# A graph network on one core: TensorE fetches 14 instead of 6 of every 125 columns of neighbour rows

### What is the reference?

```python
# first pass, once
h = concat([x[dst], x[src] - x[dst]]);  m = h @ W.T + b
m = leaky(batchnorm(m), 0.3)                       # statistics over all edges
x = layernorm(x + segment_sum(m, dst) / max(count, 1))
# three times
xs = x @ Ws;  xd = x @ Wd
e = leaky((xs * a_s).sum(-1)[src] + (xd * a_d).sum(-1)[dst], 0.2)
alpha = segment_softmax(e, dst)
x = segment_sum(xs[src] * alpha, dst) + b          # relu after the first two
```

### What was edited?

Of every 125 columns TensorE now fetches 14. Six matrices are still made by comparing ("compared"). Eight more ("marked") are made in the first pass: SyncE fills each matrix in DRAM with zeros, and GpSimd then writes the 128 ones of a column by one indirect scatter of single bytes (0x38, which is 1.0 in fp8). The byte offsets are prepared by VectorE at the start: turn, id and partition, in one 32-bit number. In a layer GpSimd gathers 111 columns per turn, TensorE picks 14 (3, 3, 3, 3 and 2 per slot), and the loads of the matrices go by `SOURCE`. `steps`, `step_i` and the zeros for the fills lie in `T3`'s space, which is unused then.

```diff
-BY_PE = (2, 1, 1, 1, 1)
+COMPARED = (2, 1, 1, 1, 1)
+MARKED = (1, 2, 2, 2, 1)
+BY_PE = tuple(a + m for a, m in zip(COMPARED, MARKED))
...
+        hot_m = [dram(f"hot_m{m}", (ITER, (1 << COLUMN_BITS) // 4)) for m in range(NM)]
...
+        marked_columns = [t[:, 0:P * 2 * HB // 4]\
+            .rearrange("c (p n) -> c p n", p=P) for t in hot_m]
+        marked_bytes = [t.bitcast(u8).rearrange("c (n a) -> (c n) a", a=1) for t in hot_m]
...
             def conv_turn(it, last):
...
                     held(msgs_stored, 16 * (c + 1))
                     sp.sem_inc(z_free, 1)
-                    for _ in range(BY_PE[b]):
+                    for _ in range(MARKED[b]):
+                        sp.dma_start(marked_columns[m][bass.ds(it, 1), :, :].rearrange("a p n -> p (a n)")
+                                     .rearrange("p (h n) -> p h n", h=2),
+                                     blank[:, None, :].to_broadcast([P, 2, HB // 4])).then_inc(blanked, 16)
+                        m += 1
+                    for _ in range(COMPARED[b]):
                         for h in range(2):
...
                 def turn(it, last):
-                    for n in range(NPE):
+                    for n, (way, m) in enumerate(SOURCE):
                         for h in range(2):
                             held(hot_free[h], (L * ITER + it) * NPE + n + 1)
-                            sp.dma_start((ein, z)[h][:, 0:HB // 4],
-                                         hot[bass.ds(2 * (it * NPE + n) + h, 1), :, :].rearrange("a p n -> (a p) n"))\
-                                .then_inc(hot_loaded[h], 16)
-                        if n == 3 and not last:
+                            if way == "compared":
+                                column = hot[bass.ds(2 * (it * NC + m) + h, 1), :, :].rearrange("a p n -> (a p) n")
+                            else:
+                                column = marked_columns[m][bass.ds(it, 1), :, h * (HB // 4):(h + 1) * (HB // 4)]\
+                                    .rearrange("a p n -> (a p) n")
+                            sp.dma_start((ein, z)[h][:, 0:HB // 4], column).then_inc(hot_loaded[h], 16)
+                        if n == NPE - 3 and not last:
                             load_alphas(it + 1)
...
-            def edge_turn(gathered, K0, it, by_pe=(0,) * SLOTS):
+            def edge_turn(gathered, K0, it, by_pe=(0,) * SLOTS, settled=False):
                 for b in range(SLOTS):
+                    if settled and b == 2:
+                        pool.wait_ge(marked, 16 * NM * (it - 1))
+                        pool.sem_inc(ring_used, 1)
...
-            with pool.Fori(1, ITER) as it:
-                edge_turn(conv_gathered, 0, it)
+            def mark_columns(it):
+                pool.wait_ge(blanked, 16 * NM * (it + 1))
+                pool.sem_inc(pool_turn, 1)
+                pool.wait_ge(marks_ready, it + 1)
+                pool.sem_inc(pool_turn, 1)
+                for m in range(NM):
+                    scatter(marked_bytes[m], mark_ring[:, m:m + 1], mark[:, :].bitcast(u8)[:, 0:1]).then_inc(marked, 16)
+
+            edge_turn(conv_gathered, 0, 1)
+            mark_columns(0)
+            with pool.Fori(2, ITER) as it:
+                edge_turn(conv_gathered, 0, it, settled=True)
+                mark_columns(it - 1)
+            pool.wait_ge(marked, 16 * NM * (ITER - 1))
+            pool.sem_inc(ring_used, 1)
+            mark_columns(ITER - 1)
...
                 for n in range(NPE):
                     g = (L * ITER + it) * NPE + n
-                    pe.wait_ge(pe_taken, g + 1)
+                    pe.wait_ge(pe_taken, g + 1 + (n < NPE % 3))
...
+                    if b == SLOTS - 1:
+                        dve.wait_ge(ring_used, it + 1)
+                        dve.sem_inc(dve_turn, 1)
+                        v.tensor_copy(mark_ring[:, :].bitcast(i16), mark_ids[:, bass.ds(it, 1), :].rearrange("p a m -> p (a m)")
+                                      .bitcast(i16)).then_inc(marks_ready, 1)
```

More of the change, by code:

```diff
@@ L48 @@
 ONE_STEP = J * 16
-BY_PE = (2, 1, 1, 1, 1)
+COMPARED = (2, 1, 1, 1, 1)
+MARKED = (1, 2, 2, 2, 1)
+BY_PE = tuple(a + m for a, m in zip(COMPARED, MARKED))
 PE_COLS = [(b, J - 1 - i) for b in range(SLOTS) for i in range(BY_PE[b])]
 NPE = len(PE_COLS)
+SOURCE = [("compared", sum(COMPARED[:b]) + i) if i < COMPARED[b] else ("marked", sum(MARKED[:b]) + i - COMPARED[b])
+          for b in range(SLOTS) for i in range(BY_PE[b])]
+NC, NM = sum(COMPARED), sum(MARKED)
+COLUMN_BITS = 21
+ONES_BITS = float(np.array([0x38383838], np.uint32).view(np.float32)[0])
 TW = C + 2
@@ L58, in build @@
     f32, i32, bf16 = mybir.dt.float32, mybir.dt.int32, mybir.dt.bfloat16
-    i16, f8 = mybir.dt.int16, mybir.dt.float8e4
+    i16, f8, u8 = mybir.dt.int16, mybir.dt.float8e4, mybir.dt.uint8
     ALU, ACT, AX = mybir.AluOpType, mybir.ActivationFunctionType, mybir.AxisListType.X
@@ L81, in build @@
         msgs = dram("msgs", (CHUNKS, P, C * J))
-        hot_ids = dram("hot_ids", (ITER * NPE, P), i32)
-        hot = dram("hot", (ITER * NPE * 2, P, HB // 4))
+        hot_ids = dram("hot_ids", (ITER * NC, P), i32)
+        hot = dram("hot", (ITER * NC * 2, P, HB // 4))
+        hot_m = [dram(f"hot_m{m}", (ITER, (1 << COLUMN_BITS) // 4)) for m in range(NM)]
         src_ids = sb("src_ids", [P, EPP + JI], i16)
@@ L89, in build @@
         mask = sb("mask", [P, J])
+        mark_ids = sb("mark_ids", [P, ITER, NM], i32)
+        mark_ring = sb("mark_ring", [P, NM], i32)
+        mark = sb("mark", [P, 1])
+        lane = sb("lane", [P, 1], i32)
         feats_pad = sb("feats_pad", [P, (NPP + GN) * C])
@@ L152, in build @@
         tri = sb("tri", [P, P])
-        steps = sb("steps", [P, P])
         before = sb("before", [P, 1])
@@ L161, in build @@
         blk_i = sb("blk_i", [P, QN], i32)
-        step_i = sb("step_i", [P, P], i32)
         owner, within = sb("owner", [P, BPP]), sb("within", [P, BPP])
@@ L171, in build @@
         pexp = sb("pexp", [P, 2, SW])
-        low = [sq[:, :, :].rearrange("p a c -> p (a c)")[:, n * TW:(n + 1) * TW] for n in range(NPE)]
+        low = [sq[:, :, :].rearrange("p a c -> p (a c)")[:, n % 6 * TW:(n % 6 + 1) * TW] for n in range(NPE)]
         spare = T3[:, :, :].rearrange("p i r -> p (i r)").bitcast(f32)
@@ L177, in build @@
         src_in = spare[:, 2 * EPP:3 * EPP].bitcast(i32)
-        hid = spare[:, EPP:EPP + NPE * P].bitcast(i32)
-        GB = EPP + NPE * P
+        hid = spare[:, EPP:EPP + NC * P].bitcast(i32)
+        GB = EPP + NC * P
         made = [spare[:, GB + h * (HB // 4):GB + (h + 1) * (HB // 4)] for h in range(2)]
+        steps, step_i = spare[:, GB:GB + P], spare[:, GB + P:GB + 2 * P].bitcast(i32)
+        mark_at = spare[:, 3 * EPP:3 * EPP + ITER * NM].bitcast(i32).rearrange("p (i m) -> p i m", m=NM)
+        blank = spare[:, GB + 2 * (HB // 4):GB + 3 * (HB // 4)]
         dst_i = rows[:, 0:EPP].bitcast(i32)
@@ L253, in build @@
         pe_taken = sem("pe_taken")
+        blanked, marks_ready, marked, ring_used = sem("blanked"), sem("marks_ready"), sem("marked"), sem("ring_used")
         split_loaded = [sem(f"split_loaded{k}") for k in range(2)]
@@ L341, in _ @@
             sp.sem_inc(lows, 2)
+            sp.sem_inc(ring_used, 1)
             sp.sem_inc(gat_stored, 16)
@@ L392, in _ @@
             with nc.allow_non_contiguous_dma(reason="ids of whole columns, one per partition, laid in rows"):
-                for n, (b, j) in enumerate(PE_COLS):
-                    sp.dma_start(hot_ids.rearrange("(i n) p -> n p i", n=NPE)[n],
+                for n, (b, j) in enumerate([at for at, of in zip(PE_COLS, SOURCE) if of[0] == "compared"]):
+                    sp.dma_start(hot_ids.rearrange("(i n) p -> n p i", n=NC)[n],
                                  src.rearrange("(p i b j) -> b j p i", i=ITER, b=SLOTS, j=J)[b, j]).then_inc(ids_turned, 16)
@@ L414, in load_hid @@
                 held(hid_free, it + 1)
-                sp.dma_start(hid, hot_ids[bass.ds(it * NPE, NPE), :].rearrange("n p -> (n p)").partition_broadcast(P))\
+                sp.dma_start(hid, hot_ids[bass.ds(it * NC, NC), :].rearrange("n p -> (n p)").partition_broadcast(P))\
                     .then_inc(hid_loaded, 16)
             def conv_turn(it, last):
-                n = 0
+                n = m = 0
                 for b in range(SLOTS):
@@ L427, in conv_turn @@
                     sp.sem_inc(z_free, 1)
-                    for _ in range(BY_PE[b]):
+                    for _ in range(MARKED[b]):
[4 more added lines that the diff above has]
+                    for _ in range(COMPARED[b]):
                         for h in range(2):
-                            held(hot_made, 2 * (it * NPE + n) + h + 1)
-                            sp.dma_start(hot[bass.ds(2 * (it * NPE + n) + h, 1), :, :].rearrange("a p n -> (a p) n"), made[h])\
+                            held(hot_made, 2 * (it * NC + n) + h + 1)
```

(30 more changed lines are left out.)

### What does the profiler show before the change?

How to read it: one execution, slowest core, us unless ns; L and a number is a source line. 1 busy time by engine, 2 the same in 40 slices (tenths; PEclk the granted TensorE clock), 3 DMA queues, 4 the chain that set the end, 5 groups by cost and what they waited for, 6 DMA issues and landing times. The chain is left out here.

```text
span 17237.5 us, 150545 instructions
## 1 busy us (share of the span) xinstructions
PE 5138.1 (30%) x46324; PEld 4704.4 (27%) x46324; DVE 7976.1 (46%) x9040; ACT 3632.0 (21%) x3618; POOL 12869.2 (75%) x13206
## 2 busy tenths in 40 slices
PE   1000000000233444444433444444442444444441
PEld 1000000000013434333432434343332434343431
DVE  2699888888873333333332333333331333333334
ACT  0122111111771111111111111111111211111111
POOL 5777777777777777777777777777777777777776
PEclk9999999999999767767765777777665777776775
DMA  9454444444763444444432444444441444444442
GB/s 304 126 157 153 146 146 145 143 144 146 274 228 102 126 120 125 121 121 122 126 109 78 126 120 126 120 126 121 121 122 48 144 121 126 121 126 121 126 120 75
DMA packets 785338, 2315.94 MB, mean 134 GB/s; under 512 B 271024, under 2 KB 296817, under 8 KB 784673
## 3 DMA queue, kind: packets, MB, share of 16 engines
q1 hardware_dynamic: 317072, 1544.98, 25.5%
q0 software_dynamic: 414240, 444.27, 15.0%
q10 hardware_dynamic: 54000, 326.42, 4.7%
HBM read 1406.91 MB, written 907.87 MB: 134 GB/s over the span
## 5 line engine op out<-in xcount | busy, mean ns | idle before, releaser
L534 POOL DMA_INDIRECT rows<-table,ring_ids x12050 | 11372.0, 944 | 3702.8 <-issue 3671.1
L903 PE MATMUL banks<-T,ein 128*128 128x198 bf16 x22050 | 2698.7, 299 | 6269.9 <-DVE rows L1314 6026.2
L903 PEld LDWEIGHTS banks<-T,ein 128*128 128x128 fp8e4 x22050 | 2475.6, 119 | 6493.1 <-issue 6361.1
L1317 DVE TENSOR_TENSOR logit<-rows,alpha_e 128x50 f32<-128x50 f32 x375 | 92.9, 248 | 6337.3 <-DMA rows<-table,ring_ids 6336.1
L1090 DVE TENSOR_TENSOR T<-banks,query 128x6272 fp8e4<-128x6272 f32 x300 | 1993.4, 6686 | 41.7 <-issue 41.7
L903 PE MATMUL banks<-T,z 128*128 128x198 bf16 x22050 | 1990.4, 248 | 19.4 <-DMA z<-hot 17.7
L794 ACT ACTIVATE banks<-exps 128x825 f32<-128x825 f32 x750 | 618.3, 857 | 6353.3 <-DVE exps L1335 6353.3
L903 PEld LDWEIGHTS banks<-T,z 128*128 128x128 fp8e4 x22050 | 1918.0, 97 | 29.4 <-issue 28.2
L1338 DVE TENSOR_TENSOR X<-rows,banks 128x1600 f32<-128x1600 f32 x375 | 1120.7, 2988 | 755.7 <-ACT X L797 749.6
L1342 DVE TENSOR_TENSOR_SCAN S<-banks,X 128x1716 f32<-128x1716 f32 x375 | 1399.3, 3732 | 28.4
L871 PE MATMUL banks<-stat,ones 128*128 128x128 f32 x2 | 0.8, 502 | 4199.5 <-DVEq L1122 4199.5
(11 more groups left out here) (249 smaller groups left out, 5563.7 us busy)
## 6 DMA issues: line engine op xcount, KB each, us to landing
ein<-hot SPq DMA_DIRECT2D x450, 784.0 KB
z<-hot SPq DMA_DIRECT2D x450, 784.0 KB
sums<-stage_rows ACTq DMA_DIRECT2D x375, 850.0 KB
hot<-T SPq DMA_DIRECT2D x300, 784.0 KB, 3.4
rows<-table,ring_ids POOLq DMA_INDIRECT x12050
conv_dst<-z SPq DMA_DIRECT2D x25, 4000.0 KB, 21.8
ein<-conv_dst SPq DMA_DIRECT2D x125, 800.0 KB, 6.2
msgs<-z SPq DMA_DIRECT2D x125, 800.0 KB, 3.9
```

The source lines that it names most:

```text
L534: return pool.indirect_dma_start(out=out_, out_offset=None, in_=table_, in_offset=at(col))
L903: last = nc.tensor.matmul(picked[n % 3].rearrange("p t r -> p (t r)"), hot_in[h][:, i, :], T3[:, h * HALF + i, :], start=(h + i == 0), sto ...
```

### What were the times without the change?

| what | value |
|---|---|
| median of 3 runs | 17225.21 us (17223.0 to 17225.28) |
| the profiled execution | 17239.24 us, span 17237.5 us |
| busy share: GpSimd (POOL) | 75% |
| VectorE (DVE) | 46% |
| TensorE matmuls (PE) / weight loads (PEld) | 30% / 27% |
| ScalarE (ACT) | 21% |
| moved by DMA | 2315.94 MB, mean 134 GB/s |

### What happened to the run time?

Run time went down by 0.53%.

| what | before | after |
|---|---|---|
| median, first comparison | 17225.24 us (4 runs) | 17131.53 us (4 runs, 17115.89 to 17159.49) |
| ratio | | 0.9947, interval [0.9931, 0.9963] |
| median, measured again with the last two experiments | 17236.9 us (21 runs) | 17206.01 us (11 runs, 17130.19 to 17223.07) |
| ratio | | 0.9975, interval [0.9965, 0.9985] |
| span of the profiled execution | 17237.5 us | 17157.7 us |

The kernel became faster by 94 us in the first comparison and 31 us in the second; 345 us was forecast. The changed kernel also spreads more: 17,116 to 17,223 us over both comparisons, where the one before stayed within 18 us.

A forecast was written before the change was run, and what follows sets the result against it. GpSimd's gather issue bounded the kernel before; after, TensorE at 140.3 us a turn, just above GpSimd's floor. From 17,225 us, 615 saved in the layers less 267 for scatters gave about 16,880 us, range 16,720 to 17,250.

The forecast's parts named there:

- The floor by GpSimd: Layer turns: 111 gathers at 1.248 us give at least 138.5 us; counting GpSimd only, the total falls 482 us to 16,743.
- The cost in the first pass: First pass on GpSimd: 200 added byte scatters at 1.34 us cost 267 us, none hidden; zero fills stay off the path.
- TensorE's pace: Layer turns: TensorE delivers 14 columns, about 9.6 us each at full clock, taken as 10, so 140.3 us a turn.
- the allowance: TensorE's column in the layers: estimated at 10 us instead of about 9.6, for extra fetches meeting stores and gathers.
- The saving of 615 us: Three layers: 75 turns, each falling from 148.5 to 140.3 us, save 615 us.
- The rival: Layers: contention slows reloads to 10.8 us a column, TensorE's turn is 151 us, total about 17,680; chance of slower 0.18.

The follow-up runs named there:

- the last two experiments: Two edits of the changed kernel: node-row split cut to 2 of 14 groups, 17112.99 us; the 200 byte scatters left out, all else kept, 16979.09 us.

### Why was the prediction wrong?

**Main cause.** The change made TensorE the limit of the layers, at 142.7 us a turn where GpSimd alone needs 138.6, and the part that the forecast had not counted is the end of TensorE's own loop: a body of 14 columns (14 x 98 matmuls, each with a weight load, 2744 instructions) is fetched again in every turn. TensorE stands 4.5 us on average at the turn's end (322.9 us in 72 gaps). At the end of one turn it then ran the next half of a column, 49 matmuls, in 6.43 us instead of 4.42: behind that gap its granted clock was 0.50 (1.2 GHz), where it had been 1.00 (2.4 GHz). With the same 14 columns in a body of 7, gone through twice, the fetches fell from 976 packets to 6, TensorE's turn to 136.2 us and the kernel to 16,735 us; with the added PSUM place of that kernel alone, and the body of 14, it stayed at 17,197 us, with 976 packets. On the rule behind it, the Trainium skill, page "Runtime: NRT & Kernel Launch", section "Instruction fetch mechanics", says that TensorE's instruction memory holds 2048 instructions and that a taken branch to code outside the current window of two pages, of 256 instructions each, stalls until it has come. The traces agree with the 2048: bodies of 6 columns (1176 of these instructions) and 7 (1372) were not fetched again, one of 14 was, 75 times. With the window of two pages, 512 instructions, they do not agree, as the two shorter bodies would then have been fetched again too; what was measured decides.

**The floor by GpSimd: right.** The prediction put a gather at 1.248 us, the floor of a turn at 138.5 us and the time of a kernel bound by GpSimd alone at 16,743 us. Both kernels that gave TensorE room, by a shorter loop body or by four load buffers, took 16,735 us, at 138.6 us a turn. That is 502 and 504 us under the kernel before as it ran beside them, where 482 was forecast.

**The cost in the first pass: right in kind, a little high.** It forecast 267 us, 1.34 us for each of 200 scatters, taken from scatters of small rows. A byte scatter took 1.28 us. The first pass grew by 242 us, of which 232 went when the scatters alone were left out. The 10 us that remain for the zero fills and the offsets are not clear of the 16 us by which two profiles of the changed kernel differ.

**TensorE's pace: the step that failed.** The prediction built TensorE's turn from 14 columns and nothing else, 9.6 us each by the rows and 10 with an allowance for contention, and put it at 140.3 us (14 x 10 is 140.0; the 0.3 is some 22 us of the forecast). The column was well read: with the short body it took 136.2 / 14 = 9.7 us, reload waits included. But the sum had no term for what lies between turns. At least 6.5 us a turn (142.7 - 136.2, the latter with GpSimd as the limit) was missed; the allowance, made for something else, hid 4 of them by luck. It fell short by 75 x (142.7 - 140.3) = about 180 us. The kernel before could not show this gap: its body of 6 columns was not fetched again, and TensorE mostly sat waiting for VectorE.

**The start of a layer: left out.** The saving of 615 us forecast for the layers was counted as 75 turns times a difference of turns, so the wait before TensorE's first half was put at nothing, without a reason. But as soon as TensorE sets the pace, a layer lasts from TensorE's first half, not from GpSimd's first gather, and TensorE starts 44 to 45 us later, since the node rows must be split first. Before, that was hidden behind GpSimd. It is 43.7 + 44.9 + 45.0 = 134 us in the profile after. With that split cut to 2 of its 14 groups, TensorE started 32 us earlier in each layer, its turns took 32 us longer in all, and the layers were 65 us shorter in all; the total of that kernel, 17,113 us, confirms the sign only.

**The sum.** Of 615 us forecast for the layers 313 came. The missing 302 are about 180 for the turn and 134 for the start, less 12 us in the stretches between. The profiled gain of 80 us is 313 less 229 for the first pass and the convolution (242 at the first pass's end, of which the convolution behind it wins back 13) and 5 at the end.

**The rival.** The prediction's strongest way to the other side was reloads slowed by contention, to 10.8 us a column and 17,680 us in all. The reload waits are there, 188 us in 2000, and taking them away with four buffers also brings the floor, 16,735 us. So either of two costs, removed, is enough: the turn without the refetch is 136.2 us, and with the loads ahead 28 halves at 4.26 us are 119 us and leave room for the gap. But contention is not what raised the turn above the forecast: the column was 9.7 us, not 10.8, and with the two buffers unchanged the shorter body reached the floor.

### What carries over to other kernels?

When work is moved to an engine that had slack, sum that engine's whole turn: the work, the gap at the loop's end, and the distance from the start of the stage to its first instruction; the first and the last were hidden while another engine set the pace, and the gap came only with the longer body. Unrolling TensorE's loop further is not free: look at the instruction queue's packets, and where they count by the turn, split the body. And if two engines stand within 3% of each other, a few microseconds a turn that a sum leaves out decide which of them sets the pace.

### What did the runs show that was not expected?

- A gap of about 4.5 us at the loop's end costs TensorE more than itself: the half behind it took 6.43 us instead of 4.42, and a turn at least 6.5 us in all.
- Kernels paced by GpSimd repeat within a few us (16,730 to 16,738); the changed kernel, paced by TensorE, spread over 107 us in two comparisons.
- Byte scatters of 128 ones into DRAM cost GpSimd no more than scatters of rows (1.28 us), and 200 fills of 1568 KB beside them left the gathers' pace of 1.25 us as it was.
